# SyncE reads the job table ahead into registers, biases travel with the weights, and the first phase is reordered

**Trace summary.** The page is one execution under the profiler, slowest core; times in us unless marked ns, Lnnn a source line. Parts: engine busy times, 40 slices in busy tenths (PEclk is TensorE's granted clock), DMA queues, the critical chain, the costliest instruction groups (busy, mean ns, idle before and its releaser), DMA issues.

```text
span 689.1 us, 11691 instructions
## 1 busy us (share of the span) xinstructions
PE 611.4 (89%) x3289; PEld 507.0 (74%) x3289; DVE 468.6 (68%) x1060; ACT 516.2 (75%) x976; POOL 407.8 (59%) x425
## 2 busy tenths in 40 slices
PE   8689999999899989999899989998999979697780
PEld 7468887877778877887688877877787767587560
DVE  4697866579765985588557966588568957595350
ACT  5589688878887887788688878787777868387550
POOL 5666277345854385437653585348588775852884
PEclk9899999999999999999999999999999999899795
DMA  8102024756895688667967699658967786657710
GB/s 243 35 31 62 2 94 107 235 192 229 285 329 191 223 290 282 229 217 269 306 202 254 237 292 314 203 223 295 289 228 265 272 287 224 225 223 273 243 39 30
DMA packets 85901, 145.94 MB, mean 212 GB/s; under 512 B 21911, under 2 KB 49486, under 8 KB 85838
## 3 DMA queue, kind: packets, MB, share of 16 engines
q1 hardware_dynamic: 79012, 132.80, 57.1%
q0 software_dynamic: 5824, 11.87, 5.2%
q10 hardware_dynamic: 1002, 0.54, 0.3%
HBM read 37.42 MB, written 12.09 MB: 72 GB/s over the span
## 4 chain that ended last, share of the span: by engine, by line
PE 54%; DVE 9%; POOL 9%; DMA 9%; SPq 8%; issue 6%; ACT 3%; ACTq 0%; DVEq 0%; POOLq 0%
PE z L1404 9%; PE y L1424 8%; PE z L1407 8%; PE z L1410 8%; PE y L1425 7%; PE y L1426 7%; DMA w_job<-w_all 5%; PE spare L1326 4%; SPq L518 4%; POOL out_dram L790 4%; DVE h_lo L1234 2%; POOL state L760 2%; POOL x_tok L783 2%; PE misc L1348 2%; DVE weighted L1181 2%
## 5 line engine op out<-in xcount | busy, mean ns | idle before, releaser
L1234 DVE TENSOR_TENSOR h_lo<-z,h_hi 128x512 fp32r<-128x512 f32 (+1 forms) x428 | 252.2, 598 | 135.3 <-ACT h_hi L914 133.2
L911 ACT ACTIVATE z<-z,b_job 128x512 f32<-128x512 f32 (+1 forms) x364 | 212.2, 583 | 98.2 <-PE z L1410 90.5
L914 ACT CAST h_hi<-z 128x512 fp32r<-128x512 f32 (+1 forms) x428 | 221.1, 517 | 13.6
L760 POOL TENSOR_TENSOR state<-state,weighted 128x512 f32<-128x512 f32 (+1 forms) x103 | 117.5, 1141 | 120.9 <-DVE weighted L1181 119.5
L1404 PE MATMUL z<-cur_hi,w_job 128*128 128x512 f32 (+1 forms) x364 | 140.9, 387 | 23.8 <-DMA w_job<-w_all 22.0
L774 POOL DMA_INDIRECT sorted_rows<-rows,position_i x112 | 118.2, 1055 | 37.0 <-issue 20.9
L1424 PE MATMUL y<-h_hi,w_job 128*128 128x512 f32 (+1 forms) x364 | 131.5, 361 | 3.2 <-DVE h_lo L1234 3.1
L1407 PE MATMUL z<-cur_lo,w_job 128*128 128x512 f32 (+1 forms) x364 | 130.3, 358 | 0.0
L1410 PE MATMUL z<-cur_hi,w_job 128*128 128x512 f32 (+1 forms) x364 | 129.7, 356 | 0.0
L1425 PE MATMUL y<-h_lo,w_job 128*128 128x512 f32 (+1 forms) x364 | 129.2, 355 | 0.0
L1426 PE MATMUL y<-h_hi,w_job 128*128 128x512 f32 (+1 forms) x364 | 128.8, 354 | 0.0
(11 more groups left out here) (164 smaller groups left out, 779.5 us busy)
## 6 DMA issues: line engine op xcount, KB each, us to landing
w_job<-w_all SPq DMA_DIRECT2D x182, 512.0 KB, 4.2
gate_bc<-gate_rows SPq DMA_DIRECT2D x72, 256.0 KB, 3.8
rows<-sorted_rows SPq DMA_DIRECT2D x28, 266.0 KB, 4.2
gate_bc<-gate_rows SPq DMA_DIRECT2D x35, 128.0 KB, 3.3
out_dram<-x_tok SPq DMA_DIRECT2D x8, 256.0 KB, 4.8
sorted_rows<-rows,position_i POOLq DMA_INDIRECT x112
b_job<-b_all SPq DMA_DIRECT2D x91, 2.5 KB
rows<-in_L_ffn_W_dram SPq DMA_DIRECT2D x4, 256.0 KB, 8.2
```

Source lines behind the costliest of these rows:

```text
L760: pool.tensor_tensor(state[job.g][:, cols_at], before, weighted[:, j % TR, 0:job.n], ALU.add).then_inc(added, 1)
L911: nc.scalar.activation(zs, zs, ACT.Gelu_apprx_tanh, bias=bias).then_inc(gelu_done, 1)
L914: nc.scalar.copy(h_hi[:, s % ZR, 0:job.n], zs).then_inc(hi_act, 1)
L1234: dve.tensor_tensor(h_lo[:, s % ZR, 0:job.n], zs, hs.bitcast(F32), ALU.subtract).then_inc(lo_done, 1)
```

**Starting point.**

| | before |
|---|---|
| median of 3 runs | 693.36 us (689.5 to 693.65) |
| profiled execution, its own time / span | 690.91 us / 689.1 us |
| busy, PE / PEld / DVE / ACT / POOL | 611.4 / 507.0 / 468.6 / 516.2 / 407.8 us |
| mean granted clock of PE | 0.961 |
| chain that ended last | PE 54%, DVE 9%, POOL 9%, DMA 9%, SPq 8%, issue 6%, ACT 3% |
| in it, by line | DMA w_job<-w_all 5%, SPq L518 (the table read) 4% |
| w_job<-w_all DMAs | 182, 4.2 us from issue to landing |
| b_job<-b_all DMAs | 91, 2.5 KB each |
| gate_bc<-gate_rows DMAs | 107, 3.3 to 3.8 us to landing |
| weighted (the combine, L1181) | 91 with b_job, mean 645 ns |

**Reference program.**

```python
def _ffn(x, Wg, bg, W1, b1, W2, b2):
    cur = x
    for r in range(R):                      # R = 4
        flat = cur.reshape(-1, h)           # 4096 x 128
        logits = flat @ Wg[r] + bg[r]
        vals, idx = jax.lax.top_k(logits, 2)
        w = jax.nn.softmax(vals, axis=-1)
        cw = jnp.sum(jax.nn.one_hot(idx, E) * w[..., None], axis=1)
        hmid = gelu(jnp.einsum('nh,ehf->enf', flat, W1) + b1[:, None, :])   # E = 4, F = 512
        y = jnp.einsum('enf,efh->enh', hmid, W2) + b2[:, None, :]
        cur = cur + jnp.einsum('ne,enh->nh', cw, y).reshape(b, s, h)
    return cur

xn = _layernorm(x)
# _attn: per channel a causal convolution over the sequence with a sum of two decaying exponentials,
#        plus xn * omega, then silu
out = x + _attn(xn, delta, alpha, beta, gamma, omega) + _ffn(xn, Wg, bg, W1, b1, W2, b2)
```

**Change tried.**

- SP no longer reads the table just before each use. It has one register for each turn of a phase for the expert, and one for the gates. At the end of a job's turn (`read_ahead`) it reads what the next full job needs; what the five half jobs need is read at turns 0 to 3 of the phase. The expert is read once for a job, where it was read three times.
- The biases are stored once behind each expert's weights in w_all and come with the second weight DMA; the 91 b_job DMAs go. That second DMA waits until the combine of the slot's previous job is done (it waited for that job's last down-matmul).
- Group 0's gate columns are cleared by POOL at the start, not after all the weight splits; group 1's still after them.
- At the start x's second batch is loaded by SP, not by ACT; ACT's small loads change places; ACT splits the weights of expert 1 ahead of the exp and the bias copies; PE transposes the first batch ahead of the biases, with 55 warm-up transposes where there were 60.
- Numbers in all of the step tables move by 0 to 7 steps; the two for the last two phases are left out below.

```diff
 WR = 3
-BR = 6
+BIAS_COL = 4 * FC * P
+WEIGHT_COLS = BIAS_COL + 8
...
+X_READ = (0, 1, 2, 3, 3)
...
 SORTED = {
-    "P": (42, 44, 51, 53), "P copy": (46, 48, 53, 57), "P split": (44, 46, 49, 55),
-    "P logits": (46, 51, 54, 57), "I": (46, 52, 55, 59), "I copy": (49, 55, 59, 62),
-    "I split": (47, 56, 59, 63), "G": 49, "G copy": 52, "ema": (22, 25, 27, 30, 34, 36), "ema tanh": 36,
-    "A": 39, "A add": 41, "gates": (7, 8, 8, 10), "tanh": 13, "weights": 15, "count": 16, "ranks": 15,
-    "places": (17, 18), "pairs": (22, 22), "order": 21, "pick": 27, "jobs": 31, "table": 35,
-    "scatter": (19, 20, 20, 20, 21, 23, 24, 24, 25, 27, 31, 33, 35, 35, 40, 42)}
+    "P": (42, 45, 51, 53), "P copy": (46, 48, 55, 57), "P split": (44, 46, 49, 55),
+    "P logits": (46, 53, 54, 57), "I": (46, 52, 56, 59), "I copy": (49, 55, 59, 62),
+    "I split": (47, 56, 59, 63), "G": 48, "G copy": 52, "ema": (22, 25, 27, 30, 34, 36), "ema tanh": 36,
+    "A": 41, "A add": 42, "gates": (7, 8, 8, 10), "tanh": 13, "weights": 15, "count": 16, "ranks": 15,
+    "places": (17, 18), "pairs": (21, 22), "order": 21, "pick": 28, "jobs": 28, "table": 37,
+    "scatter": (18, 18, 18, 19, 19, 19, 20, 20, 25, 25, 29, 31, 33, 35, 39, 42)}
...
-    "N split": (-4, 6, 22, 24, 13, 17, 19, 20), "N logits": (-4, 7, 24, 25, 14, 18, 20, 21),
+    "N split": (-4, 6, 22, 24, 13, 17, 21, 20), "N logits": (-4, 7, 24, 25, 14, 18, 20, 21),
...
-    "places": (32, 32), "pairs": (41, 43), "order": 45, "pick": 48, "jobs": 47, "table": 52,
-    "scatter": (32, 35, 35, 36, 38, 39, 39, 39, 39, 39, 40, 40, 40, 44, 45, 51),
-    "stats": (-1, -4, 7, 8, 2, 3, 4, 5), "rsqrt": (8, 8, 9, 9), "apply": (-4, -4, 14, 15, 12, 12, 13, 13),
-    "row parts": 3, "sort consts": 3, "job consts": 9, "job units": 25, "ema consts": 63,
+    "places": (32, 32), "pairs": (43, 45), "order": 45, "pick": 48, "jobs": 47, "table": 52,
+    "scatter": (32, 35, 35, 36, 36, 37, 37, 37, 37, 38, 39, 39, 39, 40, 42, 49),
+    "stats": (-1, -4, 7, 8, 2, 3, 4, 4), "rsqrt": (8, 8, 9, 9), "apply": (-4, -4, 14, 15, 12, 13, 13, 13),
+    "row parts": 4, "sort consts": 2, "job consts": 7, "job units": 28, "ema consts": 63,
...
-        w_all = sb("w_all", [P, E, 4 * F], F32R)
-        w_job = sb("w_job", [P, WR, 4 * F], F32R)
+        w_all = sb("w_all", [P, E, WEIGHT_COLS], F32R)
+        w_job = sb("w_job", [P, WR, WEIGHT_COLS], F32R)
         b_all = sb("b_all", [P, E, FC + 1])
-        b_job = sb("b_job", [P, BR, FC + 1])
+        b_job = w_job[:, :, BIAS_COL:BIAS_COL + FC + 1].bitcast(F32)
 
...
             sp.dma_start(x_tok[:, 0:TILES, :], x_v[:, 0]).then_inc(x_in[0], 16)
+            sp.dma_start(x_tok[:, tiles_of(1), :], x_v[:, 1]).then_inc(x_in[1], 16)
             load_w2(0)
...
-            number = sp.alloc_register("number")
-
-            def from_table(p, k, top):
-                sp.reg_load(number, table_i[p % 2][0:1, k:k + 1])
-                return sp.snap(number, min_val=0, max_val=top)
-
-            def job_expert(job):
-                return from_table(job.p, job.i if job.kind == "F" else 8 + job.i, E - 1)
-
-            def job_bias(j):
-                if j >= DENSE + BR:
-                    sp.wait_ge(combined, j - BR + 1)
-                sp.dma_start(b_job[:, b_slot(j), :],
-                             b_all[:, bass.ds(job_expert(JOBS[j]), 1), :].rearrange("p o f -> p (o f)")
-                             ).then_inc(job_b_in[b_slot(j)], 16)
+            turns = range(max(job.turn for job in JOBS) + 1)
+            expert_at = [sp.alloc_register(f"expert_at{n}") for n in turns]
+            gates_at = [sp.alloc_register(f"gates_at{n}") for n in turns]
+
+            def read_expert(j):
+                job = JOBS[j]
+                k = job.i if job.kind == "F" else 8 + job.i
+                sp.reg_load(expert_at[job.turn], table_i[job.p % 2][0:1, k:k + 1])
+
+            def read_gates(j):
+                job = JOBS[j]
+                k = 23 + job.i if job.kind == "F" else 18 + job.i
+                sp.reg_load(gates_at[job.turn], table_i[job.p % 2][0:1, k:k + 1])
+
+            def read_ahead(j):
+
+                job = JOBS[j]
+                here = JOBS[FIRST[job.p]:]
+                short = [n for n, other in enumerate(here) if other.kind == "X" and other.p == job.p]
+                if j + 1 < NJ and JOBS[j + 1].p == job.p and JOBS[j + 1].kind == "F":
+                    read_expert(j + 1)
+                if job.turn == 0:
+                    read_gates(j)
+                    read_gates(j + 1)
+                if j + 2 < NJ and JOBS[j + 2].p == job.p and JOBS[j + 2].kind == "F":
+                    read_gates(j + 2)
+                for n, turn in enumerate(short):
+                    if X_READ[n] == job.turn:
+                        read_expert(FIRST[job.p] + turn)
+                        read_gates(FIRST[job.p] + turn)
             def job_w1(j):
                 n = (j - DENSE) % WR
-                e = job_expert(JOBS[j])
+                e = sp.snap(expert_at[JOBS[j].turn], min_val=0, max_val=E - 1)
...
             def job_w2(j):
+
                 n = (j - DENSE) % WR
-                e = job_expert(JOBS[j])
+                e = sp.snap(expert_at[JOBS[j].turn], min_val=0, max_val=E - 1)
                 if j >= DENSE + WR:
-                    sp.wait_ge(y_full, j - WR + 1)
-                sp.dma_start(w_job[:, n, 2 * F:4 * F].bitcast(F32),
-                             w_all[:, bass.ds(e, 1), 2 * F:4 * F].rearrange("p o f -> p (o f)").bitcast(F32)
+                    sp.wait_ge(combined, j - WR + 1)
+                sp.dma_start(w_job[:, n, 2 * F:BIAS_COL + FC + 1].bitcast(F32),
+                             w_all[:, bass.ds(e, 1), 2 * F:BIAS_COL + FC + 1].rearrange("p o f -> p (o f)").bitcast(F32)
                              ).then_inc(job_w2_in[n], 16)
...
                     start = (job.b * E + job.e) * BLK
-                elif job.kind == "F":
-                    start = from_table(job.p, 23 + job.i, ZERO_GATE - BLK)
                 else:
-                    start = from_table(job.p, 18 + job.i, ZERO_GATE)
+                    top = ZERO_GATE - (BLK if job.kind == "F" else 0)
+                    start = sp.snap(gates_at[job.turn], min_val=0, max_val=top)
                 src = gate_rows[job.g][start:start + BLK] if job.kind == "D" else gate_rows[job.g][bass.ds(start, job.n)]
                 sp.dma_start(gate_bc[:, j % GR, 0:job.n], src.partition_broadcast(P)).then_inc(gate_bc_in[j % GR], 16)
...
             sp.wait_ge(zero_gate_out, 32)
+            sp.wait_ge(b_ready, 2)
+            sp.dma_start(w_all[:, :, BIAS_COL:BIAS_COL + FC + 1].bitcast(F32), b_all[:]).then_inc(biases_in, 16)
...
-                    sp.wait_ge(b_ready, 2)
+                    sp.wait_ge(biases_in, 16)
                 if job.turn == 0:
                     sp.wait_ge(table_ready, 3 * job.p)
-                    job_bias(j)
+                    read_expert(j)
                 job_w1(j)
                 if job.turn == 0:
                     load_sorted(job.p)
                 job_w2(j)
-                if not last_of_phase:
-                    job_bias(j + 1)
                 if job.turn == 1:
                     gates_out(("G", job.p, 0))
...
                 for b in range(B):
                     if j == ADD_AT["A", b] // FC + 3:
                         store_x(b)
+                read_ahead(j)
...
+            def row_parts(g):
+                if g == 1:
+                    pool.wait_ge(w_lo, 2 * E)
+                pool.iota(ident_i[g][:], pattern=[[P, NT]], base=g * GT, channel_multiplier=1).then_inc(row_consts, 1)
+                pool.memset(rows[g][:, :, GATE_COL:RW], 0.0).then_inc(row_consts, 1)
+                pool.wait_ge(row_consts, 3 * g + 2)
+                pool.tensor_copy(rows[g][:, :, ID_COL:ID_COL + 1].rearrange("p t o -> p (t o)"),
+                                 ident_i[g][:]).then_inc(row_consts, 1)
+
+            row_parts(0)
             pool.wait_ge(gate_in, 32)
...
-            def row_parts():
-                pool.wait_ge(w_lo, 2 * E)
-                for g in range(GROUPS):
-                    pool.iota(ident_i[g][:], pattern=[[P, NT]], base=g * GT, channel_multiplier=1
-                              ).then_inc(row_consts, 1)
-                    pool.memset(rows[g][:, :, GATE_COL:RW], 0.0).then_inc(row_consts, 1)
-                    pool.wait_ge(row_consts, 3 * g + 2)
-                    pool.tensor_copy(rows[g][:, :, ID_COL:ID_COL + 1].rearrange("p t o -> p (t o)"),
-                                     ident_i[g][:]).then_inc(row_consts, 1)
...
                 if DENSE_PHASE["row parts"] == s:
-                    row_parts()
+                    row_parts(1)
...
         def _(act):
-            act.dma_start(x_tok[:, tiles_of(1), :], x_v[:, 1]).then_inc(x_in[1], 16)
             act.dma_start(w1_raw[:, 0], W1[0]).then_inc(w1_in[0], 16)
-            for n, v in enumerate((delta, alpha)):
```

(32 more changed lines are left out.)

**Predicted.** PE was taken to set the time, standing still where inputs come late. 693.4 - 15 (w_job) - 4 (first phase) - 0.5 (start) = 673.9; with one microsecond for waits appearing elsewhere, 675 us, range 665 to 688.

**Effect.** Faster: a run takes 3.5% less time than it did.

| | before | after |
|---|---|---|
| median (10 runs each, same chips) | 692.4 us (687.8 to 693.7) | 667.58 us (663.2 to 671.6) |
| ratio after / before | | 0.965, 95% interval 0.9617 to 0.9682 |
| span of the profiled execution | 689.1 us | 664.4 us |
| busy, PE / PEld / DVE / ACT / POOL | 611.4 / 507.0 / 468.6 / 516.2 / 407.8 us | 601.6 / 500.0 / 469.6 / 514.3 / 407.7 us |
| mean granted clock of PE | 0.961 | 0.973 |

What follows compares the result with a forecast made beforehand.

Steps and rivals of the forecast that it cites:

- SP falls behind in half jobs: Sorted phases: SP needs 4.87 us between first-half weight DMAs, PE's work 3.7 us; SP loses about a microsecond a job.
- rest is table reads and waits: SP's half-job turn of 4.87 us: four DMAs need at most 0.5 us each, table reads and waits the remainder.
- 15 us for w_job: Sorted phases: of PE's 22.0 us of waits for w_job, 15 us come back; landing time stays.
- 4 us for the first phase: Phase 0: clearing gate rows early removes PE's 6.4 us wait; 4 us counted, since DVE soon becomes the limit.
- 0.5 us for the start: Kernel start: the reordered start gives about 0.5 us.
- Nothing for the moved steps: Step tables: no gain counted for new steps, though they touch 13.0 us of waits for POOL's state.
- way to a slower kernel: Half jobs: ACT's first gelu waits for biases, 0.8 us in each of 35, 28 us, ending near 702; slower 0.04.

**Why the prediction was right.**

Forecast were 675 us with a range of 665 to 688; measured were 667.58 us, 24.8 us less than before where 17 to 18 were forecast. The direction, the cause and the range held; the gain was taken too small.

**The main cause is that SP's reads of the job table left the half jobs.** The kernel before with the reads ahead alone took 669.62 us against 690.27 us, 20.7 of the about 25 us. PE waited 22.0 us for w_job before and 4.7 us in that kernel. The prediction said that SP falls behind in half jobs, because it needs 4.87 us a turn and PE about 3.7 us of work. The traces bear this out with a smaller margin. Before, SP's turns there were 4.9 us in the mean, of which four reads took 2.1 us and four DMAs 1.8 us, and all its waits were 1.1 us in six turns. PE, once it was fed, took 4.1 us a job in this part of the phase, not 3.7 us. After the change SP can make a turn in 2.7 us; the mean is 4.2 us, since SP now waits for jobs to be finished and their slots to come free (6.3 us in six turns). In the chain of work that ended last SP's queue fell from 8% of the span to 1%.

**The split between fewer reads, bias DMAs and moved reads was not priced, and the runs order it.** To read the expert once instead of three times gave 0.9% (684.9 us); to read one job ahead of the waits as well, with the bias DMA behind the gates' one, gave 1.6% in all (679.1 us); to move the half jobs' reads into full jobs too gave 3.0% in all (669.6 us). The last and largest step changed the place of the reads alone. To drop the 91 bias DMAs added nothing (670.0 us with them dropped, 669.6 us with them kept). The "rest is table reads and waits" of the prediction hid that reads differ: the repeated ones have medians of 267 and 273 ns, the first read of a job 632 ns and that of the gates 556 ns.

**The mis-sized term is the 15 us for w_job.** The reads ahead alone brought 20.7 us. The waits themselves fell by 22.0 - 7.2 = 14.8 us in the whole change, just as forecast, and by 17.3 us with the reads ahead alone. But the term counted only idle time, and PE's busy time fell too, from 611.4 to 604.5 us in that kernel, with the same 3289 matmuls. Part of this is the clock. Before, three waits for w_job, of 1.80, 2.59 and 4.05 us, were each followed by 2.3 to 3.4 us in which a matmul of 512 columns took 0.63 us instead of 0.40 us; the mean granted clock of these three phases was 0.98, and with the reads ahead alone it is 1.00. These stretches last 8.6 us together, with 0.43 us from one such matmul to the next where it is 0.23 us otherwise; by an estimate from these numbers the clock makes about 4 of the 6.9 us. It did not follow every gap: after waits of 1.93, 1.67 and 1.84 us in the other phases the matmuls kept their 0.39 to 0.40 us. The rest is not explained: in phases whose clock was 1.00 before as well, the same 395 matmuls are still busy for 0.6 us less (69.1 and 68.5 us). The prediction says nothing of the clock or of PE's busy time.

**The 4 us for the first phase and 0.5 us for the start held as a sum.** The wait of 6.4 us for the gate weights went, PE's busy time in 14 to 40 us rose from 19.2 to 22.9 us, and phase 0 became 3.9 us shorter. Alone, this part made phase 0 5.1 us shorter and the kernel 3.2 us faster (687.09 against 690.27 us). The reordered start was not run without the cleared gate columns, so its 0.5 us is not shown. DVE's busy time in that stretch went from 17.3 to 22.0 us of 26, and PE's longest wait there is now one of 2.2 us for ACT, so the limit did pass on in part. The granted clock of this stretch says little: it was 0.87 before and 0.83 after, but between 0.84 and 1.00 in the other kernels' traces.

**Nothing for the moved steps was right as a sum.** The whole change without them took 664.5 us, a ratio of 0.964 where the whole change has 0.965. In single traces they shorten the last phase by 4.4 us (81.4 to 77.1) and lengthen phases 2 to 6 by 6.0 us (356.8 to 362.8), where PE now waits 1.2 us for ACT at the start of each phase. At the start of the last phase PE had waited 3.67 us at once for a state addition that stood behind output scatters in POOL's queue; the new tables issue the first of these batches three steps earlier (45 instead of 48), and in that stretch no wait for a state addition is left. That this one number makes the 4.4 us was not tried.

**The way to a slower kernel was real and small.** The prediction feared that ACT's first gelu would wait for the bias in the second weight half, 0.8 us in each of 35 half jobs (its own terms, 4.2 + 0.5 - 3.7 us, give 1.0 us). It does wait, but 12.4 us in eleven waits in the whole kernel. But with the biases in DMAs of their own the time is the same, so either these waits fall into slack of ACT, or the saved DMAs pay for them; which of the two was not told apart.

The Trainium skill, in "DMA: Bandwidth & Descriptors", section "Latency and other measured facts", gives a floor of about 600 ns for a `tensor_load`. The first reads of a job and those of the gates agree with that size (medians of 632 and 556 ns before the change, 553 and 647 ns with the repeated reads gone), the repeated ones do not: the shortest of all reads here are 260 ns, so it is no floor in this kernel.

**What to carry to other kernels.**

Look at the engine that only issues: add up its turn, reads and waits included, and compare it with the shortest job, not with the mean one. If the turn is the longer one, small reads are worth moving out of the short jobs into the long ones, even where their number stays the same; to remove the repeats alone removed the cheap ones here. When waits of PE go away, count the matmuls behind them as well as the gaps, if the granted clock in those stretches was below 1.

**What the runs showed of the hardware.**

- A read of one word from SBUF into a register of SP took 260 to 1491 ns. In the kernel before, the medians by the DMA that follows were 632 (bias), 556 (gates), 273 and 267 ns (weight halves) for the same instruction; the reads that repeat the expert were the short ones. What makes a read long was not tried; with every read one job ahead the experts' median was even 858 ns.
- The start of a weight DMA took SP 0.49 us in most cases, in a few 0.8 to 1.8 us, without an event in the profile that explains it.
- The granted clock of three phases went from 0.98 to 1.00 when their longest waits (1.80, 2.59 and 4.05 us) went away. After these waits, matmuls of 512 columns took 0.63 us instead of 0.40 us for 2.3 to 3.4 us; after waits of 1.67, 1.84 and 1.93 us in three other phases they did not. So the length of the gap alone does not tell whether the clock falls.
